# Layer norm one step ahead, score rows spread by DMA, and neighbour rows used in place, in a four-layer graph network kernel

### What is the reference?

```python
def layer(x, op): return x + op(maximum(layernorm(x), 0))

# layers 0 and 3, graph attention (h = y @ W; layer 3 has W.T, and relu in place of elu)
e = leaky_relu(s1[:, :, None] + s2[:, None, :], 0.2)      # s1 = h @ a1, s2 = h @ a2
out = elu(softmax(where(adj > 0, e, -9e15)) @ h)

# layer 1, mean of the neighbours
out = relu(y @ W_self + b_self + where(deg > 0, (A @ y / max(deg, 1)) @ W_neigh + b_neigh, 0))
out = layernorm(out) * gamma + beta

# layer 2, softmax over the neighbours, for each channel
feat = softplus(y * w0 / sqrt(2) + b0)
out = softmax over j of (feat * wa + ba, where adj > 0) applied to feat
```

### What does the change do?

The pipeline gets a further stage `z`, one step ahead of `a`: it holds the layer norm's sum, centring, square, variance and rstd, and `h` alone stays in `a`. On TensorE the transposes follow the first row tile and the projection the third, in all layers. The broadcast of `s1` by matmul and copy is replaced: the scores are transposed to `[8, 128]`, copied to SBUF, written to DRAM and read back on all 128 partitions. In layer 1 the split reads the neighbour half of `hc` (now three buffers) in place of a copy in `top`. VectorE and ScalarE get new orders in all layers. The mean and maxima move from the second `pj` bank to a bank `small`.

```diff
-        s1bc = sb("s1bc", [P, N])
-        hc = sb("hc", [P, 2, T, 2 * D])
+        s1row = sb("s1row", [T, 2, P])
+        s1bc = sb("s1bc", [P, 2, N])
+        s1_rows = nc.dram_tensor("s1_rows", [2, T, P], F32).ap()
+        hc = sb("hc", [P, 3, T, 2 * D])
...
+            items = [(l, b) for l in range(LAYERS) for b in range(B)] + [None] * 3
+            for k in range(LAYERS * B):
+                step(items[k + 3], items[k + 2], items[k + 1], items[k], items[k - 1] if k else None, k % 2)
+            step(None, None, None, None, items[LAYERS * B - 1], 0)
...
+            def spread_s1(a):
+                n, par = att_item(*a), a[1] % 2
+                sync.wait_ge(S["s1row_done"], n)
+                sync.dma_start(s1_rows[par], s1row[:, par]).then_inc(S["s1dram_done"], 16)
+                sync.wait_ge(S["s1dram_done"], 16 * n)
+                flat = s1_rows[par].rearrange("(o t) p -> o (t p)", o=1)
+                sync.dma_start(s1bc[:, par], flat.to_broadcast([P, N])).then_inc(S["s1bc_done"], 16)
...
 # VectorE, layer 1 and the middle of layer 2
+                    h_A(a, half)
+                    diff_F(f, other)
+                    rden_F(f, other)
+                    if b and b[0] == MEAN:
+                        rest_B(b, other)
+                        low_B(b, other)
+                    diag_B(b)
+                    att_F(f, other)
+                    last_F(f, other)
+                    shift_B(b, other)
+                    hm_B(b, f, other)
+                    sum_A(z)
+                    cent_A(z)
+                    ovar_F(f)
...
 # ScalarE
-                    s.activation(top[:, par, :, 0:D], hc[:, par, :, D:2 * D], ACT.Copy).then_inc(S["topcopy_done"], 1)
-                    s.activation(s1bc[:].rearrange("p (t k n) -> p k t n", k=2, n=P),
-                                 tp[:].rearrange("p k (t n) -> p k t n", n=P), ACT.Copy).then_inc(S["s1bc_done"], 1)
+                    s.activation(s1row[:, par], s1t, ACT.Copy).then_inc(S["s1row_done"], 1)
...
 # ScalarE, a step whose b is in attention
+                    below_B(b, other, 0, 1)
+                    if f and f[0] in ATT:
+                        evac_M(f, other, 3)
+                    below_B(b, other, 1, 2)
+                    hT_A(a, half)
+                    evac_M(m, half, 0)
+                    below_B(b, other, 2, 3)
+                    ex_B(b, other)
+                    hp_A(a, half)
+                    elu_F(f)
+                    below_B(b, other, 3, 4)
+                    evac_M(m, half, 1)
+                    s1_A(a, half)
+                    below_B(b, other, 4, 6)
+                    evac_M(m, half, 2)
+                    sq_A(z)
+                    below_B(b, other, 6, T)
...
 # TensorE
-                        last = mm(tp[:, k], w1rep[a[0] // 3][q], hT[q].rearrange("p t n -> p (t n)"), start=True, stop=True)
+                    nc.tensor.transpose(s1t, hp[:, par, :, 0], ident[:]).then_inc(S["s1t_done"], 1)
...
                 main_M(m, half, 0)
+                tr_A(a, half)
                 main_M(m, half, 1)
                 mxt_B(b, other)
                 main_M(m, half, 2)
+                proj_A(a, b)
+                main_M(m, half, 3)
                 mbc_B(b, other)
-                main_M(m, half, 3)
                 main_M(m, half, 4)
-                if within:
-                    tr_A(a, half)
                 main_M(m, half, 5)
-                if within and not wide:
-                    proj_A(a, b)
+                s1_A(a, half)
                 main_M(m, half, 6)
-                if wide:
-                    proj_A(a, b)
-                elif within:
-                    s1_A(a)
                 main_M(m, half, 7)
-                if wide:
-                    s1_A(a)
-                elif not within:
-                    tr_A(a, half)
-                    proj_A(a, b)
```

More of the change, by code:

```diff
@@ L151, in build @@
         acc = ps("acc", [P, CH, 512])
-        tp = ps("tp", [P, 2, 512])
+        tp = ps("tp", [P, 512])
+        small = ps("small", [P, 512])
+        s1t, mx = small[0:T, 0:P], small[:, P:512]
         pj = ps("pj", [P, 2, 512])
@@ L208, in build, with run @@
         B_SELF, B_NEIGH, GAMMA, BETA, WA, BA = range(NR)
[L210 to L223, removed]
+        def run(step):
+            items = [(l, b) for l in range(LAYERS) for b in range(B)] + [None] * 3
+            for k in range(LAYERS * B):
+                step(items[k + 3], items[k + 2], items[k + 1], items[k], items[k - 1] if k else None, k % 2)
+            step(None, None, None, None, items[LAYERS * B - 1], 0)
         block = ctx.enter_context(nc.Block())
@@ L245, in _, with store @@
             sync.dma_start(xs[:, 2:B], xv[:, 2:B]).then_inc(S["x_in2"], 16)
-            sync.dma_start(betas[:], w_in["L1_gnn_ln_beta"].rearrange("(o t d) -> o t d", o=1, t=1).to_broadcast([P, T, D]))\
-                .then_inc(S["betas_in"], 16)
             ov = out.rearrange("b (p t) d -> p b (t d)", t=T)
-            for b in range(B):
+            def spread_s1(a):
[5 more added lines that the diff above has]
+                sync.dma_start(s1bc[:, par], flat.to_broadcast([P, N])).then_inc(S["s1bc_done"], 16)
+            def store(b):
                 if b < B - 1:
@@ L254, in _ @@
                 sync.dma_start(ov[:, b:b + 1], xs[:, b:b + 1]).then_inc(S["out_done"], 16)
+            for b in range(B):
+                spread_s1((ATT0, b))
+                if b == 2:
+                    sync.dma_start(betas[:], w_in["L1_gnn_ln_beta"].rearrange("(o t d) -> o t d", o=1, t=1).to_broadcast([P, T, D]))\
+                        .then_inc(S["betas_in"], 16)
+            for b in range(B):
+                spread_s1((ATT3, b))
+                if b >= 4:
+                    store(b - 4)
+            for b in range(B - 4, B):
+                store(b)
             sync.wait_ge(S["out_done"], 16 * B)
@@ L315, in add_F, with step @@
                 g.dma_start(out=x[:, b], in_=dx[:, par], accum_op=ALU.add).then_inc(S["x_done"], 16)
-            def step(a, b, m, f, half):
-                rstd_A(a)
+            def step(z, a, b, m, f, half):
+                rstd_A(z)
                 rstd_F(f)
-                beta_A(a)
+                beta_A(z)
                 add_F(f, 1 - half)
@@ L324, in _ @@
             rstd_A((0, 1))
-            run(pool, step)
+            rstd_A((0, 2))
+            run(step)
         @block.vector
@@ L346, in cent_A @@
                 dve.wait_ge(S["ln_sum"], item(*a))
-                if item(*a) - 1 > item(MEAN, B - 1):
+                if item(*a) > item(CHAN, 0):
                     dve.wait_ge(S["h_done"], item(*a) - 1)
@@ L476, in rest_B @@
                 if b[0] == MEAN:
-                    dve.wait_ge(S["topcopy_done"], b[1] + 1)
+                    dve.wait_ge(S["hc_done"], b[1] + 1)
                 else:
                     dve.wait_ge(S["top_done"], avg_item(*b))
-                v.tensor_tensor(rest[:, par, :, 0:w], top[:, par, :, 0:w], upper(top[:, par])[:, :, 0:w],
-                                ALU.subtract).then_inc(S["rest_done"], 1)
+                first = hc[:, b[1] % 3, :, D:2 * D] if b[0] == MEAN else top[:, par, :, 0:w]
+                v.tensor_tensor(rest[:, par, :, 0:w], first, upper(first), ALU.subtract).then_inc(S["rest_done"], 1)
             def low_B(b, par):
@@ L572, in last_F, with masks, step @@
                     v.tensor_tensor(x[:, f[1]], dx[:, par], x[:, f[1]], ALU.add).then_inc(S["xlast_done"], 1)
-            def step(a, b, m, f, half):
+            def masks(b, par, k):
+                miss_B(b, par, k)
+                cmp_B(b, par, k)
+            def step(z, a, b, m, f, half):
                 other = 1 - half
                 from_chan = f and f[0] == CHAN
-                if b and b[0] in ATT:
-                    sum_A(a)
+                if b and b[0] in ATT and not from_chan:
+                    h_A(a, half)
                     max_B(b, other)
-                    cent_A(a)
                     diff_F(f, other)
[L583 to L587, removed]
+                    rden_F(f, other)
                     diag_B(b)
[L589 to L592, removed]
+                    att_F(f, other)
+                    masks(b, other, 0)
                     shift_B(b, other)
                     hm_B(b, f, other)
-                    h_A(a, half)
+                    sum_A(z)
                     top_B(b, other)
@@ L598, in step @@
                     low_B(b, other)
-                    miss_B(b, other, 1)
-                    cmp_B(b, other, 1)
+                    cent_A(z)
+                    masks(b, other, 1)
                     elu_F(f, other)
[L602 to L611, removed]
+                    masks(b, other, 2)
+                    var_A(z)
+                    masks(b, other, 3)
+                elif b and b[0] in ATT:
+                    h_A(a, half)
+                    max_B(b, other)
                     diff_F(f, other)
```

(137 more changed lines are left out.)

71 lines of the change are left out of this document (24 added, 47 removed).

### What does the profiler show before the change?

How to read it: one execution, slowest core, us unless ns; L and a number is a source line. 1 busy time by engine, 2 the same in 40 slices (tenths; PEclk the granted TensorE clock), 3 DMA queues, 4 the chain that set the end, 5 groups by cost and what they waited for, 6 DMA issues and landing times.

```text
span 528.4 us, 21967 instructions
## 1 busy us (share of the span) xinstructions
PE 452.9 (86%) x9940; PEld 424.4 (80%) x9940; DVE 443.3 (84%) x837; ACT 366.3 (69%) x867; POOL 120.1 (23%) x95
## 2 busy tenths in 40 slices
PE   1669999999998988785797998989989899999995
PEld 0458889888898878674786998989979788988894
DVE  3698999999998578886779888889698999999882
ACT  1564999999995555546555666752777799888962
POOL 2201022221233245553321111111101202222000
PEclk9967999999998999998789898989998999999998
DMA  6600010111112232232001111101101111110121
GB/s 248 248 10 2 4 22 4 23 24 22 24 23 48 38 61 44 42 62 43 13 11 21 21 22 21 22 2 21 22 1 23 23 43 43 42 24 23 43 50 56
DMA packets 10365, 20.38 MB, mean 39 GB/s; under 512 B 2720, under 2 KB 2720, under 8 KB 9760
## 3 DMA queue, kind: packets, MB, share of 16 engines
q0 software_dynamic: 5616, 10.23, 10.8%
q1 hardware_dynamic: 3600, 4.52, 2.4%
q10 hardware_dynamic: 1056, 4.23, 2.1%
HBM read 6.65 MB, written 2.10 MB: 17 GB/s over the span
## 4 chain that ended last, share of the span: by engine, by line
DVE 31%; ACT 27%; PE 25%; issue 8%; POOL 2%; ACTq 0%; POOLq 0%; DVEq 0%
ACT below L811 12%; PE acc L1024 6%; PE acc L1027 6%; PE acc L1032 4%; PE pj L966 4%; DVE hits L435 3%; DVE rden L518 3%; DVE hits L443 3%; DVE cent L349 2%; DVE rest L480 2%; DVE lnsum L341 2%; DVE var L356 2%; ACT h L777 2%; DVE low L488 2%; ACT num L834 2%
## 5 line engine op out<-in xcount | busy, mean ns | idle before, releaser
L1024 PE MATMUL acc<-top,hits 128*128 128x65 bf16 x1024 | 193.2, 195 | 15.4 <-DVE hits L443 15.4
L1024 PE MATMUL acc<-rest,hits 128*128 128x65 bf16 x1024 | 193.1, 196 | 0.0
L1027 PE MATMUL acc<-rest,hits 128*128 128x65 bf16 x1024 | 193.0, 195 | 0.0
L1027 PE MATMUL acc<-low,hits 128*128 128x65 bf16 x1024 | 193.0, 194 | 0.0
L1027 PE MATMUL acc<-top,hits 128*128 128x65 bf16 x1024 | 192.9, 194 | 0.0
L1024 PE MATMUL acc<-low,hits 128*128 128x65 bf16 x1024 | 192.8, 194 | 0.0
L1032 PE MATMUL acc<-top,maskT 128*128 128x64 bf16 (+1 forms) x1024 | 144.0, 210 | 6.4 <-DVE low L488 6.4
L1032 PE MATMUL acc<-rest,maskT 128*128 128x64 bf16 (+1 forms) x1024 | 143.7, 210 | 0.0
L1032 PE MATMUL acc<-low,maskT 128*128 128x64 bf16 (+1 forms) x1024 | 143.7, 209 | 0.0
L811 ACT ACTIVATE below<-s1bc,hp 128x1024 int8<-128x1024 f32 x128 | 143.4, 1152 | 0.1
L282 POOL TENSOR_TENSOR rstd<-vare,mhalf 128x8 f32<-128x8 f32 x32 | 68.0, 2125 | 246.9 <-DVE vare L358 246.9
(11 more groups left out here) (144 smaller groups left out, 961.4 us busy)
## 6 DMA issues: line engine op xcount, KB each, us to landing
x<-dx POOLq DMA_DIRECT2D x31, 256.0 KB, 3.3
hits<-in_adj ACTq DMA_DIRECT2D x4, 1024.0 KB, 8.8
x<-betas POOLq DMA_DIRECT2D x8, 256.0 KB, 3.3
out_x<-x SPq DMA_DIRECT2D x8, 256.0 KB, 2.5
x<-in_x SPq DMA_DIRECT2D x1, 1536.0 KB, 14.7
x<-in_x SPq DMA_DIRECT2D x2, 256.0 KB, 2.7
betas<-in_L_gnn_ln_beta SPq DMA_DIRECT2D x1, 256.0 KB, 24.7
acol<-in_L_gnn_a ACTq DMA_DIRECT2D x4, 0.2 KB, 2.6
```

The source lines that it names most:

```text
L1024: mm(acc[:, c, o:o + V], C[:, par, j, rowt], cuts[s_][:, j, 0:V], start=(j == 0 and s_ == 0), stop=False)
L1027: last = mm(acc[:, c, o + V:o + VQ], miss[:, par, j, rowt], cuts[s_][:, j, V:VQ], start=False, stop=(j == T - 1 and s_ == 2))
```

### How long did it take before?

| | before |
|---|---|
| median of 3 runs | 528.9 us (528.88 to 529.17) |
| profiled execution, its own time | 530.23 us |
| its span | 528.4 us |
| TensorE matmuls, busy | 452.9 us (86%) |
| VectorE, busy | 443.3 us (84%) |
| ScalarE, busy | 366.3 us (69%) |
| GpSimd, busy | 120.1 us (23%) |
| mean granted TensorE clock, share of full speed | 0.951 |

### What was expected?

It took the busiest engine, VectorE, as the bound once the layer norm left the loops. Gains 9.6 + 7 + 6 + 2 - 2 = 22.6 us gave 506; 3 us back for new waits made 509 us, range 494 to 524.

### Faster or slower?

New time over old: 1.2046, so slower.

The changed kernel takes 637.75 us (median; 634.86 to 638.39) against 528.91: ratio 1.2046, 95% interval 1.2014 to 1.2078. It is 109 us slower.

A forecast was written before the change was run, and what follows sets the result against it.

The forecast's parts named there:

- what is left is the busiest engine: Middle layers: with the layer norm out of the loops, VectorE's work sets the step, 8.5 us in layer 1, 14.1 in layer 2.
- new waits in the rewritten orders: Whole kernel: 3 us given back from the summed gain of 22.6 us.
- Layer 1: Layer 1's step falls from 10.2 to 9.0 us, 1.2 less in each of eight items, 9.6 us.
- Layer 2: Layer 2's step falls from 15.4 to 14.5 us, 7 us in all.
- The copy of the scores: Layers 0 and 3: ScalarE's 1.02 us copy becomes perhaps 0.25; about 0.4 us a step, 6 us over 15 steps.
- The strongest way to the other side: Score rows reach sign passes late: 2 us in each of 16 attention items, 32 us, about 538 us; slower: chance 0.10.

### Why was the prediction wrong?

It forecast 509 us, 494 to 524, and the kernel took 637.75.

**The main cause.** The new orders of the instructions in the attention steps made one closed loop of each step: 21.6 us against the 15.8 us of work that VectorE has in it. With the orders of TensorE, VectorE and ScalarE in these steps replaced by ones that fit, and all else of the change kept, the kernel took 560.2 us: 77.5 of the 109 us. Swapping two instructions on GpSimd in layer 1 besides brought it to 531.5, 0.5% over the kernel before.

**The step that failed: "what is left is the busiest engine".** The prediction took the layer norm out of the loops and then went by the busy time of the fullest engine, 94% for VectorE. It never followed the new order round, and for new waits in the rewritten orders it gave back 3 us, without a reason for the size; the two repairs, which only move instructions, won back 106. In the new order the maximum's spread, which VectorE needs for its scales, stands on TensorE behind the transposes of `h`, three more row tiles and a projection; `h` stands first on VectorE and waits for `rstd`; and `rstd` waits for a variance that VectorE takes near the end of its step. The layer norm had left the old loop and entered the new one, though that is the smaller part: in a step of layer 0 VectorE stands 0.83 us for `rstd`, 2.12 for ScalarE's last eviction, which comes behind a sign pass that itself waits for VectorE's maximum, and 2.43 for the spread maximum. With its 15.8 us of work this makes 21.2 of the 21.6. Moving the maximum's spread ahead of the projection and one row tile gave 33 us by itself (604.9 us), near the 35 that adding up the loop had given.

**Layer 1: 9.6 us of gain forecast, 11 us of loss measured.** It went the way of the same step. The prediction had VectorE as the limit at 8.5 us a step; the step became 12.86 us, because VectorE stood 3.40 us for the output norm's `rstd`, which GpSimd ran behind the layer norm's. With the two swapped the step was 10.50 us. VectorE works 8.7 us of that, near the forecast's 8.5, but it still stands 0.76 us for the output norm's `rstd`, 0.70 for ScalarE's relu and 0.19 for the layer norm's `rstd`. In the 10.22 us of before it stood 0.76 us for the layer norm's square and 0.69 for the output norm's: one wait went and others came.

**Layer 2: about right.** Forecast 14.5 us a step, measured 14.26. The steps at the way into the layer took it back: 22 to 27 us each for three of them, where before they were 15 to 20; with the swap on GpSimd alone the second and third fell to 18.0 and 18.8. The two repairs together left 0.5% over the kernel before: the first step into layer 2 (24.1 us against 20.3), the step out of it (17.6 against 15.3), the first two full steps into layer 3 (20.6 against 19.3) and a stall in layer 0 (last section) still exceed it.

**The copy of the scores: not tried by itself.** ScalarE's copy of 1.02 us became one of 0.27, as forecast, and the attention step was to gain 0.4 us, since VectorE was 94% busy. That was put low: the other 6% of 16.67 us are 0.9. With fitting orders the step was 15.69 us, 1.0 less, with VectorE busy for 15.4 of it. How much of this the copy gave, and how much the orders and the early layer norm, no run separates.

**The strongest way to the other side named the wrong wait.** It was the score rows coming late through DRAM, at 538 us. With rows that are on the chip a step early, taken from other data, the kernel still took 633.3 us. The trace of the changed kernel had the sign passes waiting 60.6 us for the maximum and not for the transfer.

**The clock added to it.** Over like stretches of layer 0 TensorE's granted clock was 1.00 before and 0.83 after. In one step of layer 0 of the changed kernel TensorE waited three times for masks, 1.1 to 1.6 us, and 0.68 us for `h`. The row tile of 48 matmuls behind that took 2.5 us (0.055 us from one to the next, the 1.2 GHz level), and the later ones 1.46 us (0.030 us, at 2.4 GHz): one us of this step, inside the loop. The stretches on either side of the change of level, as length, busy us of TensorE's matmuls, its weight loads, VectorE, ScalarE and GpSimd, granted clock and DMA:

```profile
117.40:121.70 4.30, 3.62 (x54) 3.40 (x52) 1.79 (x5) 3.06 (x7) 1.20 (x2) 0.50 0.34 61
121.70:128.00 6.30, 6.30 (x162) 6.21 (x160) 3.84 (x13) 2.79 (x9) 0.00 (x0) 1.00 0.02 4
```

The Trainium skill, "TensorE: Matmul & The Clock Gate", Part 1, puts it that "the default state is throttled, and activity releases the throttle"; the trace agrees, 0.055 us from matmul to matmul behind the waits and 0.030 us later. What share of the 109 us this is was not tried by itself.

**What was not foreseen on the way.** Cutting the loop on TensorE and VectorE alone was expected to give 75 us and gave 27 (610.4 us). ScalarE took its copies of the transposes, the projection and the scores in places that no longer fitted, and waited 5.5 us a step.

### What carries over to other kernels?

When a change reorders engines that each run in program order, follow one item round all the orders until you come back to the first instruction, and add up the durations: where that period is longer than the work of the busiest engine, it is the step (21.6 us here against 15.8). A small result that another engine's long work hangs on (a maximum, an rstd) goes on its engine ahead of everything that can wait, and a stage taken one step earlier is out of the loop only if its last instruction ends well ahead of where it is used. Change all orders together; a loop opened on one engine can close again through the next.

### What did the runs show of the hardware?

A transfer of 256 KB that spreads 64 values over 128 partitions (`betas`) took 15.9 us to land in the changed kernel, where spreading a row of 4 KB to 512 KB took 3.8. The kernel before issues it at 7.8 us, in the start; the change moved it behind the third item's score rows, to 62 us. There TensorE stood for nothing that the profile shows: 3.64 us in the changed kernel, 8.04 in the one with both repairs, and that step took 25.3 us in place of 15.7. From the timeline of the latter (57.06 is the transfer's issue):

```profile
57.06 0.91 SPq L260 DMA_DIRECT2D betas<-in_L_gnn_ln_beta  x1
...
74.36 0.22 PE L1052 MATMUL acc<-low,hits 128*128 128x65 bf16 x1 [8.04 <-issue]
```

The kernel before has no such stall in layer 0, and the stall goes with the transfer. In each of the seven kernels here that issue it in layer 0, TensorE starts again 1.7 to 1.9 us after it has landed. In the one that spreads other data in place of the scores it is issued 25 us earlier, and the stall came earlier too:

```profile
36.97 0.43 SPq L261 DMA_DIRECT2D betas<-in_L_gnn_ln_beta  x1
...
53.84 0.48 PE L969 MATMUL tp<-ident,h 128*128 128x128 f32 x1 [5.57 <-issue]
```

In the kernel with both repairs the DMA queues that the profile calls `instruction` moved four packets from 42 to 57 us (the first two lines: packets, MB, share of the engines' time) and none from 57.1 to 71.5, while the transfer was in flight (the third line is all that moved):

```profile
q8 instruction: 3, 0.05, 1.4%
q14 instruction: 1, 0.01, 0.2%
...
q1 hardware_dynamic: 1103, 0.77, 16.9%
```

That TensorE ran out of instructions fits this, but was not tried. An estimate: the 9.6 us by which that step exceeds its neighbours are more than the 2.5 us by which the kernel with both repairs stays behind the one before, so the place of this one transfer may decide between a small gain and a small loss.
